# A new order of calls in all five engine programs of a four-layer graph network

### What is the reference?

```python
def reference(x, adj, ...):
    # L0: 12-head attention, edges masked by adj
    scores = q @ k.T / sqrt(32) + beta * adj      # -9e15 where adj == 0
    out0   = softmax(scores) @ v
    # L1, two steps: similarity attention, three linear maps
    a      = softmax(h @ h.T / sqrt(384)) * adj
    attn   = a / (a.sum(-1) + 1e-10)
    ctx    = (attn * upper) @ (h @ wl.T) + diag(attn) * (h @ ws.T) + (attn * lower) @ (h @ wr.T)
    h      = relu(layernorm(ctx) * g + beta)
    # L2: 12-head attention with bias 2 * adj, and an output projection
    # L3, two steps: exp(u) * adj, u from h @ m_left.T above and h @ m_right.T below the diagonal
    h      = relu(layernorm3(attention @ (h @ W_lin.T + b_lin)) * a + b)
    # after each of L0..L3:
    x = layernorm(x + layer(x))
```

### What was edited?

The lists of calls of all five programs are permuted. The functions that are called, their arguments, the tiles, the semaphores and the banks stay as they are; every call of before is made once after. In SyncE's list some loads change places, and so do calls throughout the four compute lists. The last calls of TensorE's list, from `left_right(7, 1, 0)` on, stay in place.

SyncE's list:

```diff
     load_first(3)
     load_first(5)
+    load_adj(0, 0, 2)
     load_first(4)
     load_matrix(2)
     load_x(2, 2, 4)
-    load_adj(0, 0, 2)
+    load_v_bias(0)
+    load_adj(1, 2, 8)
     load_x(3, 4, 8)
-    load_adj(1, 2, 8)
-    load_v_bias(0)
     load_matrix(3)
+    load_matrix(4)
     load_rows1(0)
     load_rows1(1)
-    load_adjT(0)
-    load_matrix(4)
     load_matrix(5)
     load_matrix(7)
     load_matrix(6)
-    load_v_bias(1)
     part_probs(2, 0)
+    join_probs(2, 0)
+    part_probs(2, 1)
     load_adjT(1)
-    join_probs(2, 0)
-    load_o_bias()
-    part_probs(2, 1)
+    join_probs(2, 1)
     load_matrix(8)
-    join_probs(2, 1)
     part_probs(3, 0)
     join_probs(3, 0)
+    load_matrix(9)
     part_probs(3, 1)
     join_probs(3, 1)
     load_matrix(10)
-    load_matrix(9)
+    load_adjT(0)
```

A stretch of TensorE's list (layers 0 and 1):

```diff
     linear(0, 0, 1, 2)
+    linear(1, 0, 0, 0)
+    context(0, 0, 1)
     similarity(1, 0, 0)
     heads_product(2, 0)
     project_q(3, 2)
-    context(0, 0, 1)
     turn_heads(2, 0)
-    linear(1, 0, 0, 0)
     linear(1, 0, 0, 1)
...
     transpose_delta3(5, 1, 0)
     transpose_delta3(5, 1, 1)
+    context3(7, 0, 1)
     left_right(6, 1, 2)
     linear3(6, 1, 0)
+    transpose_h(7, 1, 0)
     context3(5, 1, 0)
     scores3(6, 1, 0)
     linear3(6, 1, 1)
-    transpose_h(7, 1, 0)
     scores3(6, 1, 1)
     transpose_h(7, 1, 1)
+    context3(5, 1, 1)
     transpose_delta3(6, 1, 0)
-    context3(5, 1, 1)
     left_right(7, 1, 0)
```

The end of VectorE's list:

```diff
     masked_scores(7, 1, 1)
+    deltas3(7, 1, 0)
     joined_scores(7, 1, 1)
-    y_aggregate(27)
-    deltas3(7, 1, 0)
+    norm_scale3(6, 1, 1)
     deltas3(7, 1, 1)
-    norm_scale3(6, 1, 1)
     add_residual(28)
     y_stats(28)
     context_stats(7, 1, 0)
+    denominator3(7, 1, 0)
+    context_variance(7, 1, 0)
+    denominator3(7, 1, 1)
     y_aggregate(28)
-    denominator3(7, 1, 0)
-    denominator3(7, 1, 1)
-    context_variance(7, 1, 0)
     context_stats(7, 1, 1)
     centre_last(1, 0)
     context_variance(7, 1, 1)
...
     norm_scale3(7, 1, 0)
     y_stats(29)
     scale_shift_last(1, 0)
+    y_aggregate(29)
     centre_last(1, 1)
     add_residual(30)
-    y_aggregate(29)
     norm_scale3(7, 1, 1)
```

More of the change, by code:

```diff
@@ L562, in load_and_store @@
     load_matrix(12)
+    load_rows3(0)
+    load_v_bias(1)
+    load_o_bias()
     load_matrix(14)
@@ L952, in tensor_program @@
     transpose_delta(0, 1, 0)
+    similarity(0, 1, 1)
     heads_product(3, 0)
-    similarity(0, 1, 1)
-    transpose_delta(2, 0, 0)
[L956 to L960, removed]
+    linear(0, 1, 1, 0)
+    turn_heads(3, 0)
+    transpose_h(2, 0, 1)
+    linear(0, 1, 1, 1)
+    context(0, 1, 0)
+    transpose_delta(2, 0, 0)
     linear(2, 0, 0, 2)
+    similarity(2, 0, 1)
     transpose_h(3, 0, 0)
-    similarity(2, 0, 1)
     context(2, 0, 0)
@@ L966, in tensor_program @@
     transpose_h(1, 1, 0)
+    similarity(3, 0, 0)
     linear(2, 0, 1, 0)
-    similarity(3, 0, 0)
+    linear(0, 1, 1, 2)
     transpose_delta(0, 1, 1)
[L970 to L974, removed]
     linear(2, 0, 1, 1)
     linear(2, 0, 1, 2)
+    linear(1, 1, 0, 0)
+    transpose_delta(2, 0, 1)
+    context(0, 1, 1)
     linear(1, 1, 0, 1)
+    similarity(1, 1, 0)
     linear(1, 1, 0, 2)
+    context(2, 0, 1)
+    transpose_delta(3, 0, 0)
     transpose_h(1, 1, 1)
-    context(2, 0, 1)
-    similarity(1, 1, 1)
-    transpose_delta(3, 0, 0)
     linear(3, 0, 0, 0)
     linear(3, 0, 0, 1)
+    similarity(1, 1, 1)
     heads_product(3, 1)
@@ L1148, in tensor_program @@
     transpose_h(6, 0, 1)
+    linear3(6, 0, 0)
+    context3(5, 0, 0)
+    left_right(6, 0, 0)
+    scores3(4, 1, 0)
+    context3(5, 0, 1)
     project_out(7, 1)
[L1150 to L1153, removed]
     scores3(4, 1, 1)
     left_right(6, 0, 1)
-    linear3(6, 0, 0)
     left_right(6, 0, 2)
@@ L1491, in scalar_program @@
     normalise(4)
+    split_high(8)
     h_out(0, 1, 1)
@@ L1508, in scalar_program @@
     exponential(3, 0, 0)
+    relu(1, 1)
+    h_out(1, 1, 1)
     exponential(1, 1, 0)
-    relu(1, 1)
+    heads_copy(3, 1)
     relu(2, 0)
-    h_out(1, 1, 1)
+    h_out(2, 1, 0)
     exponential(1, 1, 1)
-    heads_copy(3, 1)
     normalise(7)
@@ L1711, in scalar_program @@
     linear_copy3(7, 0, 1)
+    normalise3(4, 1, 1)
+    delta_out(5, 1, 0)
+    delta_out(5, 1, 1)
     m_high(6, 1, 1)
     m_high(6, 1, 2)
-    delta_out(5, 1, 0)
-    delta_out(5, 1, 1)
     relu(7, 0)
+    relu(7, 1)
+    exponential3(6, 1, 0)
     linear_copy3(6, 1, 0)
-    exponential3(6, 1, 0)
-    relu(7, 1)
-    normalise3(5, 1, 0)
     h_high3(7, 1, 0)
     h_high3(7, 1, 1)
+    delta_out(6, 1, 0)
+    normalise3(5, 1, 0)
+    linear_copy3(6, 1, 1)
+    exponential3(6, 1, 1)
     normalise(24)
-    delta_out(6, 1, 0)
-    linear_copy3(6, 1, 1)
+    m_high(7, 1, 0)
     normalise3(5, 1, 1)
-    exponential3(6, 1, 1)
-    m_high(7, 1, 0)
     m_high(7, 1, 1)
@@ L2121, in vector_program @@
     score_max(0, 1, 2)
-    k_out(1, 0)
-    v_out(0, 0)
-    score_max(0, 1, 3)
-    heads_inverse(0, 0)
-    v_out(0, 1)
-    heads_inverse(0, 1)
+    heads_inverse(0, 0)
+    v_out(0, 0)
+    v_out(0, 1)
+    score_max(0, 1, 3)
+    heads_inverse(0, 1)
+    k_out(1, 0)
     heads(0, 0)
+    k_out(1, 1)
+    k_out(1, 2)
     add_residual(0)
     y_stats(0)
-    k_out(1, 1)
+    v_out(1, 0)
     y_aggregate(0)
-    k_out(1, 2)
-    v_out(1, 0)
     heads(0, 1)
@@ L2147, in vector_program @@
     score_max(1, 1, 0)
-    heads_inverse(1, 0)
-    exp_bias(0, 0, 0)
     score_max(1, 1, 1)
     score_max(1, 1, 2)
+    deltas(0, 0, 0)
     score_max(1, 1, 3)
+    k_out(2, 0)
     split_low(3)
+    k_out(2, 1)
+    v_out(2, 0)
+    k_out(2, 2)
     split_low(4)
-    deltas(0, 0, 0)
-    k_out(2, 0)
-    k_out(2, 1)
-    k_out(2, 2)
-    v_out(2, 0)
+    heads_inverse(1, 0)
+    heads(1, 0)
     linear_out(0, 0, 0, 0)
-    heads(1, 0)
     split_low(5)
@@ L2198, in vector_program @@
     z_stats(0, 0, 0)
+    turn_probs(2, 1)
+    z_variance(0, 0, 0)
     linear_out(0, 0, 1, 2)
-    z_variance(0, 0, 0)
-    turn_probs(2, 1)
+    heads_inverse(2, 1)
+    join(0, 0, 1)
     maxima(1, 0, 0)
-    exp_bias(1, 0, 0)
-    denominator(0, 0, 1)
-    v_out(3, 0)
     centre(0, 0, 0)
-    split_low(6)
-    join(0, 0, 1)
     z_stats(0, 0, 1)
-    heads(2, 0)
     linear_out(1, 0, 0, 0)
     z_variance(0, 0, 1)
+    v_out(3, 0)
+    exp_bias(1, 0, 0)
+    heads_inverse(2, 0)
+    heads(2, 0)
+    add_residual(4)
+    split_low(6)
     linear_out(1, 0, 0, 1)
+    linear_out(1, 0, 0, 2)
     deltas(1, 0, 0)
-    linear_out(1, 0, 0, 2)
     maxima(1, 0, 1)
-    denominator(1, 0, 0)
-    heads_inverse(2, 1)
-    add_residual(4)
+    centre(0, 0, 1)
+    y_stats(4)
     exp_bias(1, 0, 1)
@@ L2223, in vector_program @@
     score_max(3, 0, 2)
+    score_max(3, 0, 3)
     masked_delta(1, 0, 0)
-    centre(0, 0, 1)
-    score_max(3, 0, 3)
+    deltas(1, 0, 1)
+    y_aggregate(4)
     split_low(7)
-    y_stats(4)
+    denominator(1, 0, 0)
+    v_out(3, 1)
+    turn_probs(3, 0)
     linear_out(1, 0, 1, 0)
-    v_out(3, 1)
-    y_aggregate(4)
-    heads_inverse(3, 0)
     join(1, 0, 0)
-    turn_probs(3, 0)
+    linear_out(1, 0, 1, 1)
+    linear_out(0, 1, 0, 0)
     z_stats(1, 0, 0)
-    linear_out(1, 0, 1, 1)
-    deltas(1, 0, 1)
-    linear_out(0, 1, 0, 0)
+    split_low(8)
+    heads(2, 1)
+    denominator(1, 0, 1)
+    linear_out(1, 0, 1, 2)
     linear_out(0, 1, 0, 1)
-    split_low(8)
-    denominator(1, 0, 1)
     maxima(2, 0, 0)
+    add_residual(5)
     exp_bias(2, 0, 0)
-    linear_out(1, 0, 1, 2)
+    y_stats(5)
+    linear_out(0, 1, 0, 2)
+    masked_delta(1, 0, 1)
+    y_aggregate(5)
     z_variance(1, 0, 0)
-    heads(2, 1)
-    add_residual(5)
     maxima(0, 1, 0)
-    masked_delta(1, 0, 1)
-    y_stats(5)
-    deltas(2, 0, 0)
-    y_aggregate(5)
     exp_bias(0, 1, 0)
-    linear_out(0, 1, 0, 2)
     join(1, 0, 1)
     deltas(0, 1, 0)
-    denominator(2, 0, 0)
-    z_stats(1, 0, 1)
+    deltas(2, 0, 0)
     masked_delta(0, 1, 0)
     linear_out(2, 0, 0, 0)
+    denominator(2, 0, 0)
+    heads_inverse(3, 0)
     linear_out(2, 0, 0, 1)
-    z_variance(1, 0, 1)
+    denominator(0, 1, 0)
     heads(3, 0)
     maxima(0, 1, 1)
-    masked_delta(2, 0, 0)
-    centre(1, 0, 0)
     add_residual(6)
     y_stats(6)
+    centre(1, 0, 0)
+    exp_bias(0, 1, 1)
     y_aggregate(6)
-    denominator(0, 1, 0)
-    exp_bias(0, 1, 1)
     join(0, 1, 0)
+    deltas(0, 1, 1)
+    masked_delta(2, 0, 0)
     linear_out(2, 0, 0, 2)
     linear_out(0, 1, 1, 0)
+    linear_out(0, 1, 1, 1)
     maxima(2, 0, 1)
-    linear_out(0, 1, 1, 1)
-    deltas(0, 1, 1)
+    denominator(0, 1, 1)
+    join(2, 0, 0)
     exp_bias(2, 0, 1)
-    z_stats(0, 1, 0)
-    join(2, 0, 0)
-    deltas(2, 0, 1)
     score_max(3, 1, 0)
@@ L2285, in vector_program @@
     score_max(3, 1, 3)
-    z_variance(0, 1, 0)
-    maxima(3, 0, 0)
-    exp_bias(3, 0, 0)
-    linear_out(2, 0, 1, 0)
-    denominator(2, 0, 1)
-    masked_delta(0, 1, 1)
-    z_stats(2, 0, 0)
-    linear_out(0, 1, 1, 2)
```

(329 more changed lines are left out.)

493 lines of the change are left out of this document (230 added, 263 removed).

### What does the profiler show before the change?

One profiled execution on the slowest core, in us unless ns is written; L12 is line 12 of the kernel. 1 busy time (PEld: TensorE's weight loads), 2 busy tenths in 40 slices (PEclk: granted clock), 3 DMA queues, 4 the chain that ended last, 5 costly groups with the idle time before them and its releaser, 6 DMA issues. The chain is left out here.

```text
span 402.6 us, 9282 instructions; the slowest of 8 cores (399.8 to 402.6 us)
## 1 busy us (share of the span) xinstructions
PE 382.0 (95%) x3129; PEld 351.3 (87%) x3129; DVE 300.3 (75%) x1076; ACT 226.8 (56%) x711; POOL 205.3 (51%) x303
## 2 busy tenths in 40 slices
PE   8989999999999999999989999999999999999980
PEld 7979999898989898899888989998989999999850
DVE  3473879689868878889998889857675645478686
ACT  4397987657227214423657977767964244443452
POOL 2303132266325767484677491634584543564885
PEclk9989999999999999999999999999999999999996
DMA  6975025624500450203002003080010000000012
GB/s 182 220 209 123 2 60 140 191 93 126 158 0 3 125 150 0 61 0 119 1 2 60 3 2 120 0 173 7 2 59 2 15 0 2 14 3 2 20 61 79
DMA packets 19254, 26.04 MB, mean 65 GB/s; under 512 B 1284, under 2 KB 18694, under 8 KB 19206
## 3 DMA queue, kind: packets, MB, share of 16 engines
q1 hardware_dynamic: 19200, 25.43, 23.4%
q10 hardware_dynamic: 6, 0.00, 0.0%
HBM read 20.71 MB, written 4.72 MB: 63 GB/s over the span
## 5 line engine op out<-in xcount | busy, mean ns | idle before, releaser
L1282 ACT ACTIVATE probs<-scores,neg_max 128x128 f32<-128x128 f32 x192 | 74.3, 393 | 10.5 <-DVE neg_max L1813 10.5
L102 PE MATMUL psum<-high,hT_low 128*128 128x384 f32 x192 | 68.8, 358 | 0.7 <-issue 0.6
L103 PE MATMUL psum<-low,hT_high 128*128 128x384 f32 x192 | 64.7, 337 | 0.0
L104 PE MATMUL psum<-high,hT_high 128*128 128x384 f32 x192 | 64.6, 337 | 0.0
L1813 DVE CUSTOM_DVE_ANT_0 scores<-psum,edge_bias 128x128 f32<-128x128 f32 x192 | 42.5, 286 | 6.7 <-POOL edge_bias L2780 2.7
L102 PE MATMUL psum<-xT_high,low 128*128 128x256 f32 x144 | 42.9, 298 | 1.1 <-DVE low L1754 0.6
L102 PE MATMUL psum<-hT_high,low 128*128 128x256 f32 x144 | 41.4, 288 | 0.8 <-ACT delta_T L1380 0.8
L104 PE MATMUL psum<-xT_high,high 128*128 128x256 f32 x144 | 40.8, 283 | 0.0
L103 PE MATMUL psum<-xT_low,high 128*128 128x256 f32 x144 | 40.8, 283 | 0.0
L104 PE MATMUL psum<-hT_high,high 128*128 128x256 f32 x144 | 40.6, 282 | 0.0
L103 PE MATMUL psum<-hT_low,high 128*128 128x256 f32 x144 | 40.5, 281 | 0.0
(11 more groups left out here) (157 smaller groups left out, 1104.7 us busy)
## 6 DMA issues: line engine op xcount, KB each, us to landing
exchanged_probs<-scores SPq DMA_DIRECT2D x4, 768.0 KB, 3.3
probs<-exchanged_probs SPq DMA_DIRECT2D x16, 192.0 KB, 4.3
out_dram<-x SPq DMA_DIRECT2D x8, 192.0 KB, 1.9
raw<-in_L_gnn_WlT_dram SPq DMA_DIRECT2D x2, 576.0 KB, 10.7
raw<-in_L_gnn_WsT_dram SPq DMA_DIRECT2D x2, 576.0 KB, 7.9
raw<-in_L_gnn_WrT_dram SPq DMA_DIRECT2D x2, 576.0 KB, 4.4
raw<-in_L_gnn_W_leftT_dram SPq DMA_DIRECT2D x2, 576.0 KB, 4.2
raw<-in_L_gnn_W_rightT_dram SPq DMA_DIRECT2D x2, 576.0 KB, 4.4
```

Of the source, the lines that this page charges most:

```text
L102: pe.matmul(out, sl, mh, start=(i == 0), stop=False)
L103: pe.matmul(out, sh, ml, start=False, stop=False)
L104: last = pe.matmul(out, sh, mh, start=False, stop=(i == n - 1))
L1282: ins = act.activation(head_of(core.probs, k, g, pos), head_of(core.scores, k, g, pos), ACT.Exp, scale=-1.0, bias=core.neg_max[:, g, pos:p ...
```

### How long did it take before?

| | |
|---|---|
| time, median of 3 runs | 404.94 us (403.75 to 421.58) |
| the profiled execution's own time | 404.32 us |
| its span, slowest core (all cores 399.8 to 402.6) | 402.6 us |
| TensorE busy | 382.0 us (95%), 3129 matmuls |
| VectorE busy | 300.3 us (75%) |
| ScalarE busy | 226.8 us (56%) |
| GpSimd busy | 205.3 us (51%) |
| transfers | 26.04 MB, mean 65 GB/s |
| mean granted TensorE clock of the cores | 0.987 to 0.991 |

### What did the forecast say?

TensorE was taken to bound the kernel; of 4.6 us idle between start and end, 1.5 us go, 0.5 come back, and 0.3 are gained at the end: net 1.3 us, forecast 403.6 us, range 400.5 to 408.0.

### What happened to the run time?

Change in run time: +1.5%.

The changed kernel takes 409.97 us (median of four runs, 409.4 to 424.99) against 404.94 us before. The ratio is 1.0152, with a 95% interval from 1.0126 to 1.0178: slower by a percent and a half (some 6 us; the two medians themselves are 5.0 us apart). In some runs the cores of one die had a lower clock; the ratios here leave those runs out.

What follows compares the result with a forecast made beforehand.

Steps and rivals of the forecast that it cites:

- TensorE's busy time stays, and only its idle time is open: Whole kernel: TensorE, busy 381.95 of 403.00 us, keeps that sum; a better order can reach only its 21.1 us idle.
- none of TensorE's long waits is on a transfer and transfers are dense only at the start: SyncE's list: DMA share 0.73 at the start, 0.06 at 200 us, so a list for slower transfers guards against little.
- the moved calls give about 0.5 us back: Between the first 40 us and 380 us: moved calls lose about 0.5 us of what the searched order gains.
- a searched order may take 1.5 us away: Between the first 40 us and 380 us: of TensorE's 4.6 us idle, a searched order may remove 1.5.
- the start can lose or gain a few tenths: Start of the kernel: with the adjacency load ahead of a weight load, a few tenths of a us either way.
- 0.3 us are gained at the end: Final chain on ScalarE, GpSimd and VectorE from 383.94 us: moves of small operations in VectorE's last calls gain 0.3 us.
- The rival that was named: Eight and a half 40 us stretches: early-placed calls stop engines, 14.5 us lost, about 415 us; slower by over 2%: 0.06.

### Why was the prediction wrong?

The prediction was 403.6 us with a range to 408.0 us; the kernel took 409.97 us, 1.5% slower (1.0126 to 1.0178), outside the range. That the change stays within 2% was right; its side and its size were not.

The largest single cause, shown by experiment and worth about half of the loss, is one move in the list of transfers. SyncE issues its transfers strictly in the order of its list, and the loads of two 192 KB bias rows that layer 2 needs were put behind a load that waits for GpSimd. They were issued at about 184 us in place of 61 and 76 us, and the last landed at 195.2 us, where VectorE wanted them at about 192. VectorE stood still for 3.3 us and passed this on to TensorE in short waits. With the two calls put back alone, the ratio fell from 1.0152 to 1.0082, which is 2.8 us (1.4 to 4.2 by the intervals) of the 6.1 that the ratio stands for. The kernel before with only these two loads and the waiting one moved to the new place took 2.35% longer. The core on which the rows happened to land at 191.6 us had a span of 402.8 us, the others 405.9 to 407.7. Of VectorE's 3.3 us an estimated 2.1 came from one semaphore that counts both rows, where the waiting operation reads only the one that landed at 193.1 us.

Step by step:

- That TensorE's busy time stays, and only its idle time is open, was right: 380.99 us against 381.95 on the same core.
- That none of TensorE's long waits is on a transfer and transfers are dense only at the start, so that the old places in SyncE's list guard against little, is the step that failed. The row that it rests on is true, but it shows only that the old places were early enough. It says nothing about a transfer that is given a new place, and the diff showed the two rows going behind a call with two waits. The prediction put this term at nothing; its price was 2.8 us.
- That the moved calls give about 0.5 us back was mis-sized. With the rows back in place, TensorE was still idle for 2.2 us from 240 to 280 us, where it had been idle for 0 to 0.8 us before, and for 2.4 us from 80 to 160 us (80 less 77.64), where it had been idle for 0.9 (80 less 79.10). On core 2 that is 3.7 us more idle time in place of the 0.5. Cutting short three GpSimd operations that ran beside four VectorE operations (which leaves most of their values unscaled) took 1.3 us of the 2.2 away.
- That a searched order may take 1.5 us away did not come about as a whole. The stretch from 160 to 200 us did get better once the rows were in place (TensorE busy for 40.00 of 40 us, 39.52 before), by less than was lost elsewhere.
- That the start can lose or gain a few tenths was right as far as the traces show: from 0 to 80 us TensorE was idle for 4.0 us before and 3.8 after, in the mean of the eight cores.
- That 0.3 us are gained at the end did not show. On core 2 it takes 10.3 us from GpSimd's last add of a bias to the end of the chain of waits in both kernels (389.85 to 400.12 us, and 393.36 to 403.64).
- The rival that was named, a call placed ahead of its input that stops its whole engine, had the right mechanism. It was priced at 415 us as if every stretch of 40 us lost alike, and given a small chance; what came was one place, in the list of transfers.

What stays open: some 2 us of the loss. The waits of TensorE from 80 to 160 us (0.9 us on ScalarE's h, 0.8 us on VectorE's linear, 0.5 us on delta_T) are read from the trace; with the front part of all lists as before they are gone in the trace, but that mixture's time can't be compared, so what they cost is not shown. The order of the first loads was not tested by itself; with SyncE's whole old list back the changed kernel was slower (3.5% above the kernel before), and TensorE was idle for longer in the first 80 us. VectorE's 8.3 us of extra busy time are collisions with GpSimd where they were looked at; that all of them are, and what they cost beyond the 1.3 us, was not tested.

### What carries over to other kernels?

An engine that issues transfers in order passes each of its waits on to everything behind it. So when a list is reordered, write beside each transfer which wait now stands in front of it, when it is issued by that, and when it is needed; a transfer that waits for nothing and is needed soon must not stand behind one that waits. That no wait names a transfer in the kernel before is no evidence for a new order. Look also at what a wait counts: one semaphore for several rows makes a call wait for rows that it doesn't read. And a change of order can lengthen the operations themselves: compare the busy time of each engine, since equal work with more busy time points at a collision.

### What did the runs show of the hardware?

VectorE operations on 128x128 f32 with two inputs in on-chip memory took 0.28 us alone and 1.1 us beside a GpSimd operation: two `delta` operations went from 1.12 and 1.08 us to 0.29 and 0.28 when GpSimd's operation beside them was taken away, while the `u` pair, which still met one, stayed at 1.30 us. The Trainium skill, page "SBUF — State Buffer", section "Who interferes with whom", states that a VectorE instruction with two SBUF inputs contends with a GpSimd instruction that reads SBUF; the trace agrees, and so does its 1.1 us, which is close to the 1.0 to 1.05 us that one GpSimd operation lasts here. Over the whole kernel, with only the order of calls changed, the mean of `delta<-delta,adj` at line 2037 went from 392 to 632 ns, which fits more such collisions.

A long stall of TensorE costs more than its own length. In the kernel before with the three loads moved, after 8.5 us without work on core 2 the granted clock was 0.50, and it was still 0.57 in a stretch of 4 us in which TensorE was busy throughout; matmuls of 384 columns started every 0.32 us there at first, where they start every 0.17 us at a clock of 1.00. Short waits as in the changed kernel left the clock where it was, at 1.00 in each stretch from 80 to 280 us.
